# Row stores issued in their own step, GpSimd's q times running sum placed between row additions, and a reordered tail in an attention and mixture-of-experts kernel

### What does this kernel compute?

```
h   = layernorm(x) * (1 + scale_a) + shift_a
q, k = elu(h @ Wq.T) + 1, elu(h @ Wk.T) + 1;  v = h @ Wv.T      # 16 heads of 16
per chunk of 128 tokens:
    num  = (mask(q k^T)) v + q S
    kcum = cumsum(k) + z
    den  = sum(q * kcum)                 # q times the running sum
    out  = num / den;  S += k^T v;  z += sum(k)
x1  = x + gate_a * (out @ Wo.T + bo)
h2  = layernorm(x1) * (1 + scale_m) + shift_m
top 2 of 8 experts for each token, softmax weights w
out = x1 + gate_m * sum_e w_e * expert_e(h2)
```

### What was edited?

The gate's store gets a semaphore of its own. The store of h2 is issued in the step that makes it, ahead of the spreading of v by heads; the store of the gate stays in the next step. GpSimd waits for the h2 store alone before it writes h2, and makes q times the running sum behind two of the four row additions. VectorE's order changes a little in the steps. In the tail, GpSimd, ScalarE, TensorE and VectorE get other orders, and the last gathers wait for the token list alone, which is written as integers by one operation.

```
-                wait(sp, rows_out, 32 * (b.n - 1))
+                wait(sp, gates_out, 16 * (b.n - 1))       # load_mod
...
                 if last_route:
-                    rows_of(last_route)
+                    rows_gate(last_route)
...
                     den_by_rows(front)
+                if route:
+                    rows_h(route)
                 if front:
                     v_by_heads(front)
-            def rows_of(b):
+            def rows_h(b):
                 sp.wait_ge(S["row_on"], 2 * (b.n + 1))
-                rows_h(b)
-                rows_gate(b)
...
# GpSimd
-                wait(gp, rows_out, 32 * b.n)
+                wait(gp, rows_out, 16 * b.n)
...
+            def row_shift(b, tiles):
+                for t in tiles:
                     gp.wait_ge(S["h2_on"], TILES * b.n + t + 1)
                     ins = gp.tensor_tensor(h2[:, t, 0:D], h2[:, t, 0:D], mod_all[b.p][:, 0, :], ALU.add)
...
                     row_h(route, xhat)
+                    row_shift(route, range(2))
                 if front:
                     q_times_kcum(front)
+                if route:
+                    row_shift(route, range(2, TILES))
...
             def tail(a, r):
-                gp.wait_ge(ga_in[a.p], 16 * (a.h + 1))
+                x_and_bias(a)
                 gate_weights(a)
-                x_and_bias(a)
                 norm2(r)
                 row_h(r, xhat)
+                row_shift(r, range(TILES))
...
-            wait(gp, S["tok_on"], 4)
-            wait(gp, rows_out, 32 * BATCH)
+            wait(gp, S["tok_on"], 1)
+            wait(gp, rows_out, 16 * (BATCH + 1))
+            wait(gp, gates_out, 16 * (BATCH - 1))
# ScalarE, tail
                 rden_rows_of(a)
+                normalise_x1(r)
                 lower(a, 2)
-                normalise_x1(r)
+                route_h(r, RH_ORDER[0])
                 lower(a, 3)
-                for k in RH_ORDER:
-                    route_h(r, k)
+                route_h(r, RH_ORDER[1])
# TensorE, tail
                 numerator(a, 1)
-                scores(a, 3)
                 wait(pe, rden_all, KH)
                 route_h(r, RH_ORDER[0])
+                scores(a, 3)
                 out_project(a, 1)
-                numerator(a, 2)
                 pe.wait_ge(S["h2T_on"], KH * r.n + 1)
                 route_h(r, RH_ORDER[1])
+                numerator(a, 2)
                 update_state(a, 2)
+                route_logits(r)
                 out_project(a, 2)
-                route_logits(r)
# VectorE, steps
-                if attend:
+                if attend and is_first(attend):
+                    mask(attend, 0)
+                    invert_den(attend)
+                elif attend:
                     invert_den(attend)
                     mask(attend, 0)
...
                 if attend:
+                    normalise(attend, 0)
                     mask(attend, 2)
-                    normalise(attend, 0)
...
                 if front:
+                    k_max(front, 1)
                     k_sum(front, 0)
-                    k_max(front, 1)
# VectorE, tail
                 residual(r, 3)
+                mean2(r)
                 route_lists(before)
                 keep_state(a, 0)
                 mask(a, 1)
-                mean2(r)
...
                 keep_state(a, 2)
+                keep_carry(before)
+                keep_logits(r)
+                route_top(r)
                 residual(a, 2)
                 for t in range(TILES - 1):
                     mean2_tile(a, t)
-                keep_carry(before)
-                keep_logits(r)
-                route_top(r)
```

More of the change, by code:

```diff
@@ L345, in adaln_kernel @@
         x1_out = [sem(f"x1_out{p}") for p in range(2)]
-        rows_out = sem("rows_out")
+        rows_out, gates_out = sem("rows_out"), sem("gates_out")
         w1_in = [sem(f"w1_in{q}") for q in range(2)]
@@ L524, in step @@
                     den_by_rows(front)
+                if route:
+                    rows_h(route)
                 if front:
                     v_by_heads(front)
-            def rows_of(b):
+            def rows_h(b):
                 sp.wait_ge(S["row_on"], 2 * (b.n + 1))
-                rows_h(b)
-                rows_gate(b)
-            def rows_h(b):
                 sp.dma_start(row_tiles[b.n, :, :, 0:ROW_G], h2[:, :, :]).then_inc(rows_out, 16)
@@ L537, in rows_gate @@
                 sp.dma_start(row_tiles[b.n, :, :, ROW_G:ROW],
-                             mod_all[b.p][:, 2, :].unsqueeze(1).to_broadcast([P, TILES, D])).then_inc(rows_out, 16)
+                             mod_all[b.p][:, 2, :].unsqueeze(1).to_broadcast([P, TILES, D])).then_inc(gates_out, 16)
             def tail(a, r):
-                rows_of(before(r))
+                rows_gate(before(r))
                 load_mod(a)
@@ L552, in tail @@
                 rows_gate_end(a)
-                sp.wait_ge(S["row_on"], 2 * (r.n + 1))
                 rows_h(r)
@@ L674, in row_h @@
                         .then_inc(S["h2_on"], 1)
-                for t in range(TILES):
+            def row_shift(b, tiles):
+                for t in tiles:
                     gp.wait_ge(S["h2_on"], TILES * b.n + t + 1)
                     ins = gp.tensor_tensor(h2[:, t, 0:D], h2[:, t, 0:D], mod_all[b.p][:, 0, :], ALU.add)
-                ins.then_inc(S["row_on"], 1)
+                if t == TILES - 1:
+                    ins.then_inc(S["row_on"], 1)
             def step(early, front, attend, route):
@@ L730, in scatter @@
                 q = e % 2
+                if e == 0:
+                    wait(gp, S["tok_on"], 4)
                 wait(gp, S["scat"], 16 * SLOT_TILES * e)
@@ L1786, in route_weights @@
                     return
-                wait(dve, rows_out, 32 * b.n)
+                wait(dve, rows_out, 16 * b.n)
                 v.tensor_tensor(h2[:, :, D:D + EXPERTS], weighted[:, 0, :, :], weighted[:, 1, :, :], ALU.add)\
@@ L1976, in _ @@
             dve.wait_ge(S["lists_on"], BATCH - 1)
+            v.scalar_tensor_tensor(out=tok_i[:, 0, :], in0=lists[:, 0, :], scalar=float(P), in1=lists[:, 1, :],
+                                   op0=ALU.mult, op1=ALU.add).then_inc(S["tok_on"], 1)
             v.scalar_tensor_tensor(out=tok_f[:, 0, :], in0=lists[:, 0, :], scalar=float(P), in1=lists[:, 1, :],
@@ L1980, in _ @@
                 .then_inc(S["tok_on"], 1)
-            dve.wait_ge(S["tok_on"], 2)
-            v.tensor_copy(tok_i[:, 0, :], tok_f[:, 0, :]).then_inc(S["tok_on"], 1)
+            dve.wait_ge(S["tok_on"], 3)
             v.tensor_tensor(tok_i[:, 1, :], tok_f[:, 1, :], tok_f[:, 0, :], ALU.add).then_inc(S["tok_on"], 1)
```

### Where does the old version spend its time?

The page is one execution under the profiler, slowest core; times in us unless marked ns, Lnnn a source line. Parts: engine busy times, 40 slices in busy tenths (PEclk is TensorE's granted clock), DMA queues, the critical chain, the costliest instruction groups (busy, mean ns, idle before and its releaser), DMA issues.

```text
span 428.2 us, 10580 instructions
## 1 busy us (share of the span) xinstructions
PE 357.1 (83%) x4042; PEld 304.2 (71%) x4042; DVE 303.6 (71%) x864; ACT 223.7 (52%) x395; POOL 228.9 (53%) x279
## 2 busy tenths in 40 slices
PE   3695989989979978998987997986189999999980
PEld 0553768778768767777877877974079999879970
DVE  7572594899897689897897786869618667566730
ACT  1764556765755754863772772447035555434510
POOL 4233125494293274473555543571267888888664
PEclk9999799999999989998998998997569999999996
DMA  8203402503712631550560460586278888886444
GB/s 249 97 0 77 150 4 64 193 8 74 242 48 63 184 114 38 164 162 20 132 211 11 109 194 2 152 277 205 76 207 237 208 170 195 226 227 132 55 51 49
DMA packets 50285, 54.32 MB, mean 127 GB/s; under 512 B 6838, under 2 KB 42551, under 8 KB 50239
## 3 DMA queue, kind: packets, MB, share of 16 engines
q1 hardware_dynamic: 43070, 40.98, 32.4%
q0 software_dynamic: 7168, 12.72, 15.0%
HBM read 31.84 MB, written 17.65 MB: 116 GB/s over the span
## 4 chain that ended last, share of the span: by engine, by line
PE 30%; DVE 18%; POOL 17%; DMA 15%; issue 9%; SPq 6%; ACT 3%; POOLq 1%; DVEq 0%
DMA token_rows<-mod_all 6%; POOL out L735 5%; SPq L482 4%; POOL h L673 4%; PE bank L1120 4%; PE bank L1234 3%; DMA x_sb<-x 3%; DMA rden_rows<-rden_flat 2%; POOL kcum L631 2%; DVE in_slot L1832 2%; POOL h L677 2%; PE quad L1176 2%; PE quad L1450 2%; PE quad L1451 2%; PE quad L1452 2%
## 5 line engine op out<-in xcount | busy, mean ns | idle before, releaser
L735 POOL DMA_INDIRECT out<-x,tok_i x32 | 52.4, 1636 | 16.5 <-DVE x L2014 8.3
L724 POOL DMA_INDIRECT xg<-token_rows,tok_i x32 | 35.3, 1104 | 24.7 <-DVE tok_i L1983 13.2
L673 POOL TENSOR_TENSOR h<-xhat,mod_all 128x256 f32<-128x256 f32 x28 | 25.1, 926 | 36.1 <-DMA token_rows<-mod_all 31.3
L1176 PE MATMUL quad<-qT,k_bd 32*128 32x128 f32 (+1 forms) x1024 | 38.5, 281 | 5.1 <-ACT sT L818 4.2
L1234 PE MATMUL bank<-wog,oT 128*128 128x256 f32 x128 | 37.5, 418 | 6.1 <-DVE oT L1684 6.1
L1176 PEld LDWEIGHTS quad<-qT,k_bd 32*128 32x128 f32 x1024 | 34.0, 190 | 11.2 <-ACT sT L818 4.9
L1694 DVE TENSOR_TENSOR sT<-quad,causal_sub 128x512 f32<-128x512 f32 x64 | 40.5, 673 | 1.0 <-PE quad L1176 1.0
L1012 ACT ACTIVATE in_hi<-quad 128x512 fp32r<-128x512 f32 x32 | 19.1, 598 | 40.9 <-PE quad L1452 40.5
L818 ACT ACTIVATE sT<-quad 128x256 f32<-128x256 f32 x64 | 23.0, 382 | 31.3 <-DVE sT L1694 31.3
L647 POOL TENSOR_TENSOR x<-x_sb,bo_g 128x256 f32<-128x256 f32 x32 | 22.3, 731 | 31.5 <-issue 31.3
L1450 PE MATMUL bank<-w_hi,in_hi 128*128 128x256 f32 x128 | 37.0, 289 | 0.3 <-DVE in_lo L1999 0.3
(11 more groups left out here) (227 smaller groups left out, 1004.1 us busy)
## 6 DMA issues: line engine op xcount, KB each, us to landing
x_sb<-x SPq DMA_DIRECT2D x8, 512.0 KB, 4.5
v_bd<-v_tok SPq DMA_DIRECT2D x32, 128.0 KB, 2.5
out<-x SPq DMA_DIRECT2D x8, 512.0 KB, 6.3
token_rows<-mod_all SPq DMA_DIRECT2D x8, 512.0 KB, 6.3
w_sb<-w1T SPq DMA_DIRECT2D x8, 512.0 KB, 4.2
w_sb<-w2T SPq DMA_DIRECT2D x8, 512.0 KB, 5.5
token_rows<-h SPq DMA_DIRECT2D x7, 528.0 KB, 5.0
rden<-rden_rows SPq DMA_DIRECT2D x56, 64.0 KB, 2.3
```

The lines of the kernel that those rows point to most:

```text
L673: gp.tensor_tensor(h2[:, t, 0:D], xhat[:, t, :], mod_all[b.p][:, 1, :], ALU.mult)\
L724: gp.indirect_dma_start(out=xg[q][:, t, :], out_offset=None, in_=rows, in_offset=bass.IndirectOffsetOnAxis(ap=tok_i[:, 0, at:at + 1], axis=0),
L735: gp.indirect_dma_start(out=out_rows, out_offset=bass.IndirectOffsetOnAxis(ap=tok_i[:, 1, at:at + 1], axis=0), in_=y_sb[q][:, t, :], in_of ...
L1176: last = mm(quad[:, r, to], k_bd[b.p][at, k, 2 * t + c, :, :], qT[b.p][at, k, t * P + c * SUB:(t + 1) * P], start=True, stop=True)
```

### How long did it take before?

| | |
|---|---|
| time, median of 3 runs | 430.06 us (427.98 to 430.34) |
| profiled execution: time, span | 429.89 us, 428.2 us |
| mean granted TensorE clock | 0.935 |
| PE busy | 357.1 us, 83% |
| DVE busy | 303.6 us, 71% |
| POOL busy | 228.9 us, 53% |
| ACT busy | 223.7 us, 52% |
| DMA packets | 50285, 54.32 MB |

### What was expected?

The prediction took the gate's store in GpSimd's wait to delay the product TensorE needs, with VectorE's routing chain the next limit. Steps 6 us, tail 2.5 us and 1 us sum to 9.5 us: 420.5 us, range 414.5 to 426 us.

### Did it help?

The edit saved 3.1% of the run time.

| | before | after |
|---|---|---|
| time, median | 429.02 us (4 runs) | 416.17 us (4 runs, 412.77 to 417.15) |
| ratio, 95% interval | | 0.969 (0.962 to 0.976) |
| profiled execution: time, span | 429.89 us, 428.2 us | 417.15 us, 415.4 us |
| mean granted TensorE clock | 0.935 | 0.943 |
| PE, DVE, POOL, ACT busy | 357.1, 303.6, 228.9, 223.7 us | 352.5, 305.2, 229.4, 222.7 us |

The kernel became 3.1% faster. (The forecast started from 430.06 us, the median of three runs; with a fourth run the median before is 429.02 us.) The first view is GpSimd's timeline (with one row of VectorE, from its own timeline) in the step of the kernel after that answers to the earlier trace rows: start, us, engine, what, [idle before <- what ended it].

A forecast was written before the change was run, and what follows sets the result against it.

The forecast's parts named there:

- the mechanism: Routed steps: GpSimd idles 5.96 us for the gate's store before writing h2, delaying q times the running sum; the change ends this.
- the expert stage: Experts after the tail: predicted to stay as before, with no gain or loss counted.
- GpSimd's 31.3 us of waiting: GpSimd's total waits: not the gain, since TensorE waits for the product only 7.2 us in all.
- The term of the steps: Five steps where TensorE waits about 2 us for the product: 1.2 us gained in each, 6 us.
- forecast 3.6 us: Routed steps: GpSimd's multiplications start about 3.6 us sooner, with xhat ready at 214.9 us.
- The tail's term: Tail: 2.5 us from the biased x moving into idle time, 1 us for other orders and the shorter token list.
- the step: Tail part of the prediction: biased x falls into GpSimd's idle time, no longer holding back the second norm of batch 6.
- The opposite case: Steps: v's spreading queues behind the h2 store, numerators wait 2 us in each of six steps, 433 us; slower 0.06.

### Why was the prediction right, and where it was off?

The forecast was 420.5 us, a gain of 9.5 us; measured were 416.17 us, and a gain of 12.9 us. The direction and the range held, and the mechanism was the one named. That the sum came so near is in part luck: the steps gave 8.4 us more than forecast, the tail 2.7 us less, and the expert stage, which was to stay, cost 2.5 us.

**The cause was the one named.** GpSimd had to wait 5.96 us in a step until the store of the gate had landed before it could write h2, and q times the running sum, made behind it, ended too late for TensorE. With nothing changed but the stores and their semaphores the kernel took 420.1 us, ratio 0.974, against 0.969 for the whole change. With VectorE's new order and no change to the stores it took 430.0 us, ratio 1.002. With the h2 store left in the next step and only the gate's store out of the wait, everything else as changed, the kernel took 418.19 us, ratio 0.974 (0.970 to 0.978). So the gate's store in the wait is shown as the main cause of what was won. That the h2 store is issued a step earlier brought nothing that the timed runs can tell from the whole change (0.969, 0.962 to 0.976).

**GpSimd's 31.3 us of waiting was rightly not taken as the gain.** The kernel with the late h2 store shows it best: GpSimd still waited 19.2 us for a store in four steps, and the steps were 29.6 to 32.2 us all the same, since in all but one of them the product was there when TensorE came to it.

**The term of the steps was mis-sized: predicted 6 us, measured 14.4 us by the trace.** It had counted TensorE's idle time alone: about 2 us of wait in each of five steps, cut to 1.2 us because VectorE's routing would limit next. In the first four steps the size was right: idle time fell by 1.24, 1.26, 1.09 and 0.98 us, and TensorE then waited up to 1.1 us for the routing. (In the second of them the idle time that went was mostly not the product's: it had waited 0.56 us for that and 2.5 us for VectorE's work behind a late load of x.) Two things were missing. One is TensorE's clock: behind a wait of 2.2 us, or those behind the load, the granted clock fell from 1.00 to 0.50 for some matmuls, so that each step held 1.1 to 1.5 us more of matmul time, and the last 1.8 us, 6.9 us in all. The granted clock of 0.95 in each of these steps of the kernel before was the sign of it. The other is the last step, where the idle time fell by 2.9 us and not by 1.2 us, since there no routing wait took the place of the product's.

**VectorE's order adds once the store is out of the way.** It was given no term of its own. With that order put back the kernel took 421.1 us, ratio 0.977 where the whole change has 0.969, and the steps were 2.8 us longer in all. Alone on the kernel before it brought nothing (430.0 us, ratio 1.002): TensorE no longer waited 5.3 us for oT and kT, but 2.5 us longer for the product and 3.8 us longer at two other places, so its idle time stayed at 18 us. Of several waits in a row on one engine, an early one is worth something only when the last has gone.

**Placing the product between the row additions was not needed for the gain.** The prediction let the product end 4.4 us earlier with two additions behind it. GpSimd's multiplications started 3.5 us earlier, near the forecast 3.6 us, but the product ended 3.3 us earlier, since VectorE's second scan, for which it waits, ended 1.1 us later in the step than before. With all four additions ahead of the product the kernel took 417.97 us, the same ratio of 0.969. The second product waits 1.16 us for VectorE's second scan either way. This holds with the h2 store issued early. With the late h2 store the product was at most 0.6 us early, and two additions take 1.4 us, so by an estimate from these numbers TensorE would wait again if all four went ahead of it; that pair no run has. In the profiles the last step alone was 2.1 us longer without the placing; the timed runs do not confirm it, and this stays open.

**The tail's term failed: predicted 3.5 us, measured about 0.8 us.** The biased x did move into GpSimd's idle time, and xhat of batch 6 began 6.2 us into the tail in place of 8.6 us, as the step said. But the tail's end hung on another chain, the attention output, norm and routing of batch 7: the normalisation of its last row tile began 22.6 us into the tail in place of 22.7 us. With the old tail orders put back the kernel took 417.23 us, ratio 0.968, and the tail was 0.34 us longer. The shorter token list brought 0.42 us, from the last list matmuls to the first gather.

**The expert stage did not stay.** From the first gather to the end it took 121.2 us before and 123.7 us after. It took 120.4 to 121.7 us in all three profiled kernels without the new token list and first-scatter wait, and 123.1 to 123.7 us in all five with them. GpSimd's first two scatters hold most of it. From the first gather to the end of the fourth scatter passed 26.8 us before and 28.9 us after. The kernel before, and the kernel after, with an instruction of VectorE that runs beside the scatter:

```profile
326.39 1.63 POOL L735 DMA_INDIRECT out<-x,tok_i  x1 [1.65 <-DVE x L2014]
328.33 1.56 POOL L735 DMA_INDIRECT out<-x,tok_i  x1 [0.31 <-DVE x L2014]
...
341.37 1.22 DVE L1987 TENSOR_TENSOR w_lo<-w_sb,w_hi 128x1024 fp32r<-128x1024 f32 x1
341.50 2.52 POOL L735 DMA_INDIRECT out<-x,tok_i  x1 [0.31 <-DVE x L2014]
```

```profile
311.34 1.22 DVE L1998 TENSOR_TENSOR w_lo<-w_sb,w_hi 128x1024 fp32r<-128x1024 f32 x1
311.41 2.65 POOL L741 DMA_INDIRECT out<-x,tok_i  x1 [1.57 <-DVE x L2025]
314.22 1.21 DVE L1998 TENSOR_TENSOR w_lo<-w_sb,w_hi 128x1024 fp32r<-128x1024 f32 x1
314.37 2.50 POOL L741 DMA_INDIRECT out<-x,tok_i  x1 [0.31 <-DVE x L2025]
```

The two long scatters at the start come with that part of the change in every profile. They are not new, though: the kernel before has one too, at 341.50 us. In all eight profiles each scatter of 2.5 us or more began 0.06 to 0.15 us behind the start of this instruction of VectorE, and one that began together with it (0.00 or 0.01 us) took 1.63 us. So the change seems to have moved the first scatters by a tenth of a microsecond into a worse place beside VectorE. No run isolated that, nor which of the two edits did it; the cause is open.

**The opposite case did not occur.** The spreading of v was to queue behind the h2 store and hold the numerators back by 2 us in each of six steps, to 433 us. Its transfers landed 2.8 us after issue in place of 2.5 us, and in all TensorE waited 0.3 us for them.

### What carries over to other kernels?

When an engine waits for several transfers on one semaphore, ask which of them guards the buffer that it is about to write; the gate's store guarded another, and a semaphore of its own brought most of the gain. Size the gain at the bottleneck engine, and add what its clock loses behind the wait: here the slower matmuls cost nearly as much (6.9 us) as the idle time itself (7.5 us). A reordering that brings nothing today may bring a per cent once the wait behind it has gone, so measure it again then.

### What did the runs show of the hardware?

VectorE and GpSimd slowed each other. VectorE's scan of 128x512 took 1.23 us on average in the late steps before and 1.68 us after. What runs beside it has changed. The second scan of a step, at 220.78 us, lay inside GpSimd's row multiplications and took 1.21 us, and the four multiplications 4.01 us. After, the multiplications end before the scans and take 2.82 us, and the second scan starts at 213.25 us, while GpSimd makes the first product: it took 2.18 us, and ended 1.08 us behind that product. Each scan of 2.17 to 2.31 us in the steps from 80 us on of the kernel after, of that with the stores alone and of that with the additions ahead of the product ended 1.07 to 1.09 us behind a product that ran when it began. The second product waits for this scan, so this ate a part of what the earlier start gained.

```profile
L1660 DVE TENSOR_TENSOR_SCAN kcum<-ones,kT 128x512 f32<-128x512 f32 x6 | 7.4, 1227 | 0.0
```

```profile
L1667 DVE TENSOR_TENSOR_SCAN kcum<-ones,kT 128x512 f32<-128x512 f32 x6 | 10.1, 1679 | 0.0
```

GpSimd's four row multiplications ranged from 2.79 to 4.67 us in these traces. The Trainium skill, "GPSIMD Engine Reference" (Key points), states that GpSimd shares its SBUF interfaces with VectorE and contends with VectorE instructions that have two SBUF inputs; the scan is one, and the trace agrees.

TensorE's clock did not follow the length of one wait alone. In the kernel before it fell to 0.50 after waits of 2.2 us, and after the pair of 1.85 and 0.65 us. After one of 0.7 us, in the last step of the kernel with the additions ahead of the product, a stretch of 4 us had 0.60. After one of 1.4 us in the kernel with the late h2 store the step's clock stayed 1.00.
